# Latent attention with 64-row score matmuls and 32-column mixing matmuls, pooled inputs kept once, and a new order of work on every engine

### What does this kernel compute?

```python
GQ = (x @ wgq).reshape(Bx, Sx, LATENT_HEADS, LAT_HD).transpose(0, 2, 1, 3)
GK = _pool_to_latents(x @ wgk).reshape(Bx, N_LATENTS, LATENT_HEADS, LAT_HD).transpose(0, 2, 1, 3)
GV = _pool_to_latents(x @ wgv).reshape(Bx, N_LATENTS, LATENT_HEADS, LAT_HD).transpose(0, 2, 1, 3)
lsc = jnp.einsum('bhsd,bhnd->bhsn', GQ, GK) / np.sqrt(LAT_HD).astype(np.float32)
lsc = jnp.where(lmask[None, None], lsc, -jnp.inf)
lp = jax.nn.softmax(lsc, axis=-1)
rem = jnp.einsum('bhsn,bhnd->bhsd', lp, GV)
rem = rem.transpose(0, 2, 1, 3).reshape(Bx, Sx, LATENT_DIM) @ r_out_w
...
gl = jax.nn.sigmoid(jnp.einsum('bhsd,hd->bhs', Q, gate_local_w))[..., None]
gr = jax.nn.sigmoid(jnp.einsum('bhsd,hd->bhs', Q, gate_remote_w))[..., None]
out = gl * local + gr * rem
```

### What does the change do?

In layer 1 the latent keys keep four heads instead of eight: the lower 64 rows hold heads 0 to 3, the upper 64 rows heads 4 to 7, and the scores are matmuls of 64 rows by 256 columns, two into different banks. Both banks are filled in one step. The latent values are one 128x128 matrix, and the mixing is four matmuls of 32 output columns each, into 32 partitions of one bank. The pooled x is kept once; its product with the value weights is issued twice, for either half of the partitions. In layer 0 the loops become written-out lists in another order, and the lists of layer 1 and of the last part are reordered on all engines; the two table-driven feed-forward schedules of layer 0 are folded into them. One wait moves behind a helper (`wait_alone`), the wait for all low weight parts moves into `project`, and memory of the same size stays reserved.

```diff
-        lS = [sb(f"latent_scores{t}", [P, CH, LAT]) for t in range(TILES)]
-        lE = [sb(f"latent_probs{t}", [P, CH, LAT]) for t in range(TILES)]
+        lS = [sb(f"latent_scores{k}", [P, TILES, HH, LAT]) for k in range(2)]
+        lE = [sb(f"latent_probs{k}", [P, TILES, HH, LAT]) for k in range(2)]
...
-        GK = sb("latent_k", [P, CH, LAT])
-        GV = sb("latent_v", [P, LP, P])
+        GK = sb("latent_k", [P, HH, LAT])
+        GV = sb("latent_v", [P, P])
...
-                def x_twice(at):
-                    dve.wait_ge(pooled, at.after(2, 1))
-                    nc.vector.tensor_copy(xpT[:, :, 1, at.g * GL:(at.g + 1) * GL],
-                                          xpT[:, :, 0, at.g * GL:(at.g + 1) * GL]).then_inc(pooled, 1)
-
...
                 def latent_v(at):
                     dve.wait_ge(gq_out, at.after(1, 1))
-                    nc.vector.tensor_tensor(GV[:], fill_bank(at, "l", 0)[:, GT + LAT:GT + LAT + P].unsqueeze(1).to_broadcast([P, LP, P]),
-                                            head_v[:].rearrange("p l h d -> p l (h d)"), ALU.mult).then_inc(gkv_out, 1)
+                    nc.vector.tensor_tensor(GV[:], fill_bank(at, "l", 0)[:, GT + LAT:GT + LAT + P],
+                                            head_v[:].rearrange("p h d -> p (h d)"), ALU.mult).then_inc(gkv_out, 1)
...
                 def fill(at, kind, n):
+                    if kind == "s" and n:
+                        return
                     b = fill_bank(at, kind, n)
                     i = JOB[at.n, kind, n]
-                    if i >= 2:
-                        of, before, m = JOBS[i - 2]
+                    for of, before, m in JOBS[max(i - 2, 0):i if kind == "s" else max(i - 1, 0)]:
...
                         for c in range(DC):
-                            last = nc.tensor.matmul(b[:, GT + LAT:GT + LAT + P], xpT[:, c].rearrange("p a l -> p (a l)"),
-                                                    Wg[:, c, P:2 * P], start=(c == 0), stop=(c == DC - 1))
+                            for a in range(2):
+                                last = nc.tensor.matmul(b[half(a), GT + LAT:GT + LAT + P], xpT[:, c, :],
+                                                        Wg[:, c, P:2 * P], start=(c == 0), stop=(c == DC - 1))
...
                     if kind == "s":
                         pe.wait_ge(gkv_out, at.after(1, 1))
-                        last = nc.tensor.matmul(b[:], GQ[:, n * P:(n + 1) * P], GK[:].rearrange("p h l -> p (h l)"),
-                                                start=True, stop=True)
+                        for t in range(TILES):
+                            for k in range(2):
+                                last = nc.tensor.matmul(fill_bank(at, "s", k)[:, t * HH * LAT:(t + 1) * HH * LAT],
+                                                        GQ[half(k), t * P:(t + 1) * P],
+                                                        GK[half(k)].rearrange("p h l -> p (h l)"), start=True, stop=True)
+                                if t == TILES - 1:
+                                    last.then_inc(filled[kind], 1)
+                        return
...
                     if kind == "m":
                         pe.wait_ge(lPT_out, at.after(2, 2))
                         for u in range(LP):
-                            last = nc.tensor.matmul(b[:, 0:GT], GV[:, u, :], lPT[:, u, :], start=(u == 0), stop=(u == LP - 1))
+                            rows = slice(u * 2 * DH1, (u + 1) * 2 * DH1)
+                            last = nc.tensor.matmul(b[rows, 0:GT], GV[:, rows], lPT[:, u, :], start=True, stop=True)
```

The reordering, as it looks on TensorE in layer 0 (the loop is gone, its first steps are these):

```diff
-                for n in range(LAST.n):
-                    at = At(n)
-                    for j in range(BLOCKS):
-                        for k in range(2):
-                            turn(at, j, k)
-                        for job in FILL[2 * j]:
-                            fill(at.next(), *job)
-                        scores(*ahead(at, j, 2, False))
...
+                scores(At(0), 0, first=True)
+                fill(At(0), "v", 2)
+                fill(At(0), "v", 3)
+                fill(At(1), "x", 0)
+                scores(At(0), 1)
+                idle(At(0))
+                scores(At(0), 2)
+                turn(At(0), 0, 0)
+                turn(At(0), 0, 1)
+                fill(At(1), "q", 0)
+                mix(At(0), 0, 0)
+                mix(At(0), 0, 1)
```

More of the change, by code:

```diff
@@ L414, in _ @@
                 nc.gpsimd.memset(Vs[:, 0, :], 0.0)
-                build_window_masks(nc, pool, masks, mask_step)
+                build_window_masks(nc, pool, masks, mask_step, mask_settled)
                 ffn.zeros(pool)
-                others.gpsimd(pool)
-                phases.set_constants(pool)
-                for k in range(2):
-                    norm(FIRST, 0, k)
-                for n in range(LAST.n):
-                    for j in range(BLOCKS):
[L424 to L431, removed]
+                norm(At(0), 0, 0)
+                norm(At(0), 0, 1)
+                norm(At(0), 1, 0)
+                norm(At(0), 1, 1)
+                norm(At(0), 2, 0)
+                norm(At(0), 2, 1)
+                norm(At(0), 3, 0)
+                others.gpsimd(pool)
+                ffn.over_scale(pool, 0)
+                norm(At(0), 3, 1)
+                norm(At(1), 0, 0)
+                norm(At(1), 0, 1)
+                root(At(0), 0)
+                norm(At(1), 1, 0)
+                root(At(0), 1)
+                norm(At(1), 1, 1)
+                norm(At(1), 2, 0)
+                ffn.over_scale(pool, 1)
+                norm(At(1), 2, 1)
+                norm(At(1), 3, 0)
+                norm(At(1), 3, 1)
+                norm(At(2), 0, 0)
+                norm(At(2), 0, 1)
+                norm(At(2), 1, 0)
+                norm(At(2), 1, 1)
+                norm(At(2), 2, 0)
+                root(At(1), 0)
+                ffn.over_scale(pool, 2)
+                norm(At(2), 2, 1)
+                norm(At(2), 3, 0)
+                ffn.times_scale(pool, 0)
+                norm(At(2), 3, 1)
+                root(At(1), 1)
+                norm(At(3), 0, 0)
+                norm(At(3), 0, 1)
                 norm(LAST, 1, 0)
+                root(At(2), 0)
+                root(At(LAST.n - 1), 1)
                 norm(LAST, 1, 1)
@@ L508, in square, with phase_highs @@
                     phases.square(act, m, t, phase_bank[m.n, 1 + t], squares)
-                for n in range(LAST.n):
-                    at = At(n)
[L512 to L518, removed]
-                        for job in FILL[2 * j]:
-                            fill(at.next(), *job)
[L521 to L531, removed]
+                def phase_highs():
+                    act.wait_ge(q_proj, 4 * GROUPS_ALL)
+                    phases.highs(act)
@@ new lines, in _ @@
+                fill(At(0), "x", 0)
+                high(0)
+                high(1)
+                high(2)
+                fill(At(0), "q", 0)
+                fill(At(0), "q", 1)
+                high(3)
+                fill(At(0), "q", 2)
+                high(4)
+                fill(At(0), "q", 3)
+                high(5)
+                high(6)
+                high(7)
+                exps(At(0), 0, 0)
+                high(8)
+                exps(At(0), 0, 1)
+                exps(At(0), 1, 0)
@@ L542, in _ @@
+                square(At(0), 1)
                 attention_high(LAST, 0, 0)
@@ L676, in _ @@
-                inverse(LAST, 1, 0)
+                fill(At(0), "x", 0)
+                low(0)
+                low(1)
+                low(2)
+                low(3)
+                low(4)
+                fill(At(0), "k", 0)
+                low(5)
+                fill(At(0), "k", 1)
+                fill(At(0), "k", 2)
+                low(6)
+                fill(At(0), "k", 3)
+                fill(At(0), "v", 0)
+                fill(At(0), "v", 1)
+                maximum(At(0), 0, 0, first=True)
@@ new lines, in _ @@
+                fill(At(0), "v", 2)
+                maximum(At(0), 0, 1, first=True)
+                maximum(At(0), 1, 0)
+                maximum(At(0), 1, 1)
+                fill(At(0), "v", 3)
+                inverse(At(0), 0, 0)
+                inverse(At(0), 0, 1)
+                low(7)
+                low(8)
+                fill(At(1), "x", 0)
+                maximum(At(0), 2, 0)
+                maximum(At(0), 2, 1)
+                phases.angles(dve)
+                phases.turns_off(dve, 0)
@@ new lines, in _ @@
+                ffn.rounds(dve, 1, 1)
+                maximum(At(2), 3, 0)
+                ffn.scales(dve, 2)
+                attention_low(At(2), 1, 1)
+                fill(At(3), "k", 0)
+                inverse(At(2), 2, 1)
+                maximum(At(2), 3, 1)
+                fill(At(3), "k", 1)
+                residual(At(2), 0)
+                ffn.rounds(dve, 1, 2)
+                ffn.rounds(dve, 1, 3)
+                fill(At(3), "k", 2)
```

(111 more changed lines are left out.)

1154 lines of the change are left out of this document (646 added, 508 removed).

### What does the profiler show before the change?

The page is one execution under the profiler, slowest core; times in us unless marked ns, Lnnn a source line. Parts: engine busy times, 40 slices in busy tenths (PEclk is TensorE's granted clock), DMA queues, the critical chain, the costliest instruction groups (busy, mean ns, idle before and its releaser), DMA issues. The chain is left out here.

```text
span 396.2 us, 10851 instructions; the slowest of 8 cores (391.7 to 396.2 us)
## 1 busy us (share of the span) xinstructions
PE 359.6 (91%) x4053; PEld 313.7 (79%) x4053; DVE 293.1 (74%) x1060; ACT 250.6 (63%) x792; POOL 190.5 (48%) x231
## 2 busy tenths in 40 slices
PE   7698999989998999998999999999998879799993
PEld 5686998879887988787888688888786669699872
DVE  1387557867668559578487996979899877979973
ACT  3655365865664666894358899888889843325323
POOL 6003022344222424796562497657784832727633
PEclk9999999999999999999999999999999998899999
DMA  6999000300031044000002010020010000000001
GB/s 142 286 272 246 22 2 2 67 17 2 2 80 30 2 106 109 29 2 2 2 0 55 2 30 15 2 55 5 2 40 4 2 2 1 2 0 13 15 13 67
DMA packets 12627, 17.27 MB, mean 44 GB/s; under 512 B 1568, under 2 KB 9760, under 8 KB 12192
## 3 DMA queue, kind: packets, MB, share of 16 engines
q1 hardware_dynamic: 12576, 16.59, 16.2%
HBM read 10.03 MB, written 1.05 MB: 28 GB/s over the span
## 5 line engine op out<-in xcount | busy, mean ns | idle before, releaser
L405 POOL TENSOR_TENSOR a_probs<-a_probs,a_inv 128x512 f32<-128x512 f32 x32 | 33.4, 1050 | 103.7 <-DVE a_inv L579 103.7
L453 ACT ACTIVATE a_probs<-a_scores,a_negmax 128x128 f32<-128x128 f32 x128 | 49.8, 395 | 6.8 <-DVE a_negmax L208 6.7
L1501 ACT ACTIVATE c_probs<-c_scores,c_negmax 128x128 f32<-128x128 f32 x128 | 49.7, 398 | 0.2
L1377 POOL TENSOR_TENSOR c_probs<-c_probs,c_inv 128x512 f32<-128x512 f32 x32 | 34.2, 1080 | 18.6 <-DVE c_inv L1698 18.5
L208 DVE CUSTOM_DVE_ANT_0 a_scores<-a_score,masks 128x128 f32<-128x128 f32 x128 | 29.0, 283 | 7.1 <-PE a_score L766 6.8
L490 ACT COPY a_probsT<-a_trans 128x512 f32<-128x512 f32 x32 | 17.4, 586 | 22.3 <-PE a_trans L783 22.2
L208 DVE CUSTOM_DVE_ANT_0 c_scores<-c_score,masks 128x128 f32<-128x128 f32 x128 | 29.0, 283 | 3.3 <-PE c_score L2159 2.6
L2779 PE MATMUL d_down<-d_w,d_hT 128*128 128x256 f32 x96 | 24.1, 404 | 2.6 <-ACT d_hT L2820 2.0
L1501 ACT ACTIVATION_READ_ACCUMULATOR c_probs<-c_scores,c_negmax 128x1 f32 x128 | 25.1, 196 | 0.0
L453 ACT ACTIVATION_READ_ACCUMULATOR a_probs<-a_scores,a_negmax 128x1 f32 x128 | 24.6, 193 | 0.0
L2779 PEld LDWEIGHTS d_down<-d_w,d_hT 128*128 128x128 f32 x96 | 18.9, 202 | 6.2 <-ACT d_hT L2820 2.4
(11 more groups left out here) (301 smaller groups left out, 1269.5 us busy)
## 6 DMA issues: line engine op xcount, KB each, us to landing
a_v_shifted<-a_v SPq DMA_DIRECT2D x6, 512.0 KB, 6.3
a_staged<-L_attn_w_qkv SPq DMA_DIRECT2D x5, 512.0 KB, 11.7
c_v_shifted<-c_v SPq DMA_DIRECT2D x12, 128.0 KB, 2.4
x<-L_attn_x SPq DMA_DIRECT2D x4, 256.0 KB, 10.2
a_staged_o<-L_attn_w_out SPq DMA_DIRECT2D x2, 512.0 KB, 13.9
out<-x SPq DMA_DIRECT2D x8, 128.0 KB, 1.7
d_rows<-L_ffn_w_down SPq DMA_DIRECT2D x1, 704.0 KB, 10.4
d_rows<-L_ffn_w_gate SPq DMA_DIRECT2D x1, 640.0 KB, 5.2
```

The lines of the kernel that those rows point to most:

```text
L405: nc.gpsimd.tensor_tensor(e[:], e[:], inv[:, j % 2, k, :].unsqueeze(2).to_broadcast([P, QUAD, 2 * W]), ALU.mult).then_inc(normed, 1)
L453: last = nc.scalar.activation(E[j % 2][k][:, u, :], Sm[k][:, u, :], ACT.Exp, bias=negmax[:, k, u:u + 1], scale=-1.0, accum_out=sums[:, j % ...
L1377: nc.gpsimd.tensor_tensor(e[:], e[:], inv[:, j, k, :].unsqueeze(2).to_broadcast([P, QUAD, 2 * W]), ALU.mult).then_inc(normed, 1)
L1501: last = nc.scalar.activation(E[j][k][:, u, :], Sm[k][:, u, :], ACT.Exp, bias=negmax[:, k, u:u + 1], scale=-1.0, accum_out=sums[:, j, k, u ...
```

### How fast was the old version?

| | |
|---|---|
| time, median of 3 runs | 397.96 us (396.38 to 439.03) |
| profiled execution | 398.17 us |
| its span, slowest core (7) | 396.2 us |
| TensorE, matmul busy | 359.6 us, 91% |
| VectorE busy | 293.1 us, 74% |
| ScalarE busy | 250.6 us, 63% |
| GpSimd busy | 190.5 us, 48% |
| granted TensorE clock, core 7 | 0.990 |

### What did the forecast say?

The prediction took TensorE to bound the kernel where the computation changes. It summed 1 us (first group), 6 us (other three groups) and 2.5 us (new orders) to 9.5 us off 398.0: 388.5 us, between 381 and 397.

### What happened to the run time?

Run time went down by 1.1%.

The kernel after takes 392.49 us (median of 4 runs, 391.54 to 393.56), the kernel before 397.29 us. The ratio is 0.9887, 95% interval 0.9845 to 0.993: faster by about 4.5 us, 1.1%, going by the ratio (the medians are 4.8 us apart). The profiled execution took 392.87 us, its slowest core 389.8 us.

A forecast was written before the change was run, and what follows sets the result against it.

The forecast's parts named there:

- about 7 us by the new latent matmul forms: Layer 1's latent matmuls: 1 us gained in the first of four groups plus about 6 us in the other three.
- 2.5 us by the new orders of layer 0 and the last part: New orders fill idle time in the first 50 us and from 320 to 350 us: 2.5 us together.
- Latent scores and mixing were to fall by 9.7 us: TensorE: scores lose about 3.9 of 7.8 us, mixing keeps about 1.9 of 7.7 us; sum about 9.7 us.
- 3.4 us less were forecast: VectorE's key and value products: some 0.85 us less for each of four groups, 3.4 us, small copy uncounted.
- of the other three groups' 7.3 us I expect most: Groups after the first: of 7.3 us of TensorE saving about 6 us returns, VectorE and ScalarE leaving little room.
- 1 us in the first group: First of four groups has unused matmuls around it anyway, so only the shorter chain counts: some 1 us.
- two stretches up to 300 us: From 200 to 300 us TensorE is busy 47.89 and 49.50 of each 50 us, ahead of VectorE and ScalarE.
- a way to the other side: Both-banks wait and new orders delay VectorE or ScalarE from 200 to 300 us, layer-0 order costs 2 us: 400 us.

### Why was the prediction right in direction and range, and twice too large?

The forecast was 388.5 us, 9.5 us faster, from about 7 us by the new latent matmul forms and 2.5 us by the new orders of layer 0 and the last part. The kernel became 4.5 us faster by the ratio of its runs (medians 392.49 against 397.29 us). That is what is left of about 4.8 us by the new order of layer 0, 3.9 us by the matmul forms and 1 us by the last part, less about 5 us that the new order of layer 1 costs.

**The main cause of the measured gain is the new order of layer 0.** With it alone the kernel took 393.74 us, 0.9878 of the kernel before measured beside it (0.9831 to 0.9924), which is 4.8 us less. TensorE was idle 6, 3, 2, 1 and 2 us in the five stretches of 30 us up to 150 us before, and with the written-out list, together with the new forms, 4, 1, 0, 1 and 0 us. The forecast gave layer 0 and the last part 2.5 us together, an estimate "with little under it", though TensorE was busy 41 of the first 50 us and the other engines far less. The term was undersized by at least half. The last output product of layer 0 even starts 7.1 us earlier after the change; the rest of that is lost again before layer 1's first projection.

**The saving on the changed matmuls was nearly right, what TensorE got of it was not.** Latent scores and mixing were to fall by 9.7 us; they fell by 8.4 (7.8 to 4.5 and 7.7 to 2.6 us). The 64-row products of 256 columns, two side by side, are 1.7 times as fast as the 128-row products of 512 columns over zero-padded keys, the 32-column products 3.0 times as fast as the full-width ones. The Trainium skill, page "TensorE: Matmul & The Clock Gate", part 3 (packing small matmuls), gives 3.07 times for four row tiles of 512 columns; this trace agrees for four column tiles of 256 columns. But TensorE's busy time fell by 5.3 us only, as all other matmuls, unchanged, counted 2.4 us more between more waits. VectorE was priced well: 3.4 us less were forecast, 3.2 us came (107.5 to 104.3 us in layer 1's attention).

**The step that failed for the forms is "of the other three groups' 7.3 us I expect most", about 6 us, beside 1 us in the first group.** A stretch in which TensorE is busy 95 to 99% was taken as bound by TensorE down to the load of the next engine. With the new forms alone, TensorE's busy time in layer 1's attention fell from 121.4 to 116.1 us, and the stretch from 128.3 to only 126.3 us: 0.6 us came back up to the start of the second group and 1.5 us in all the rest. ScalarE's load doesn't set the floor: with 11 us of its work taken out as well, the stretch fell by a further 1.4 us only; a lighter VectorE was not tried. More than half of the saving turned into short waits of TensorE on copies of ScalarE and steps of VectorE in the same chain (1.0, 0.8, 0.8 us and less). The last 48 us of that stretch got no shorter at all; TensorE had been idle 4.8 us there, VectorE busy 43.6 us. The forecast rested on two stretches up to 300 us, busy 95.8 and 99%; in the 20 us behind them, the end of the attention, TensorE was busy 15.6 us, VectorE 17.7 us and ScalarE 17.9 us. In other words, an engine with 7 us of idle time in 128 us is already in part held by the others, and which 5 us are taken out of it matters.

**What the forecast left out is that the new order of layer 1 costs time.** It listed it only as a way to the other side. With the whole change but the order of layer 1 the kernel took 387.39 us, 5 us less than the whole change and 9.8 us less than before. So the parts of the change that are good are worth what was forecast in sum, but that sum agrees by luck: layer 0 and the last part were priced too low by about 3 us and the forms too high by about as much. A part that was priced at nothing takes half of it back.

Shown of these 5 us: 2.2 us are lost between the last output product of layer 0 and the first projection of layer 1 (1.2 us by TensorE's wait for a normalisation on VectorE that took 2.41 us instead of 0.41 us beside four memsets of GpSimd, 0.8 us by early transposes ahead of the projection). With the memsets behind the next step, and with the transposes of x moved ahead of 14 matmuls without use, the wait was gone, this way was 1.4 us shorter, and the kernel took 391.11 us, 1.4 us less, though not clear of the noise. Another 0.4 us are in the attention itself (126.7 against 126.3 us). The remaining 2 us or so are not settled.

Some cores lost about 1.3 us in the attention of layer 1 while TensorE's granted clock was lower for a short while (0.79 over 7 us on one core, where it had been busy 7.15 of the 10 us before). Another core, busy the same 7.15 us, kept the full clock. In the profiled executions a loss of this kind, 0.7 to 2.2 us, befell 3, 5 and 6 of 8 cores in the kernels with both the new forms and the new order of layer 1, 4 of 8 with the old forms in the new order, and 1, 1, 4 and (ScalarE's row sums left out) 7 of 8 with the new forms in the old order; with the old forms in the old order it befell none of 24 cores. So both the forms and the new order seem to bring it; why, no run tests. The profiles also differ by about 1 us in layer 0 for the same code.

**The last part's order is worth about 1 us at most.** The forecast priced it only together with layer 0. With the old one in the kernel after the time was 392.63 against 392.49 us; on top of the old layer 1 the new one brought 1.1 us (388.45 to 387.39 us), less than the intervals can tell from nothing. In the traces, at the same mean granted clock, the new last part is about 0.9 us shorter (71.7 to 71.9 against 72.6 to 73.0 us at 0.99).

### What carries over to other kernels?

Shortening an instruction on the busiest engine pays in full only where that engine doesn't also wait: sum its idle time over the whole stretch before, its end included. Here it was 7 of 128 us, and 2.0 of 5.3 us came back. When a change has several parts, take them apart on the chip before keeping it; here one of three orders undid half of what the rest had won, and two steps of it (memsets beside a VectorE step that TensorE waits for, early transposes ahead of the first projection) could be read from the trace. Before blaming a step on an engine, see whether the engine waits behind it anyway: the unused matmuls stood out in the timeline, and the wait behind them was what counted. An order of work belongs to the durations it was made for: the new one of layer 1 cost 8 us of its attention with the old instructions and 0.4 us with the new.

### What did the runs show of the hardware?

A VectorE tensor_scalar of 128x256 f32, 0.41 us for the same step in the kernel before, took 2.41 us, from 0.08 us after the start of the first of four GpSimd memsets that ran back to back (183.93 to 186.28 us) until just after the end of the last; it wasn't let in between them. With the memsets elsewhere it took 0.41 us again. By the Trainium skill, page "SBUF — State Buffer", section "SBUF: two separate sides", VectorE and GpSimd share a pair of ports, and where a VectorE instruction needs the pair too, whichever of the two starts first has it for its whole length. The trace agrees in that the later one waited, and here it waited for four instructions in a row, 2.0 us in all; which port it waited for the trace doesn't show.

Taking the row sums out of 128 exponentials of ScalarE (read-outs of 0.19 us each, 25 us by the sum of their lengths) lowered its busy time by 11 us only (106.4 to 95.5 us). The exponentials took 398 ns each with them and 397 ns without, but cover 49.7 us with them and 40.4 us without, core 6: without the read-outs they overlap one another, and about half of a read-out's span lies inside its exponential's.
